# Layer norms in eight chunks, and the experts' sums turned back one chunk later

## The edit

In the layer norm, statistics, aggregation, power, scaling and copy are issued per chunk of four tiles, with the statistics three chunks ahead of the scaling on VectorE. GpSimd raises four columns at a time, and clears the earlier stages' semaphores behind the last power. VectorE scales the first two tiles of a chunk, ScalarE the other two, by an activation whose bias is -mean * rstd, a new small VectorE operation. In the experts, the transposes of a chunk's sum stand behind the make of the next chunk's unit 3, and the addition to `resid` ahead of VectorE's work for unit 4; the first chunk (for VectorE the first batch of two) is issued outside the loop.

```diff
--- before.py
+++ after.py
@@ -221,11 +221,14 @@
         mv = sb("mv", [P, 2 * NT])
         rstd = sb("rstd", [P, NT])
         power = sb("power", [P, NT])
+        offset = sb("offset", [P, NT])
         xh = [sb(f"xh{i}", [P, CH]) for i in range(2)]
-        stats_step, mv_ready, pow_set, rstd_ready = sem("ss"), sem("mv"), sem("pw"), sem("rs")
-        xh_ready, t_ready, t_copied = sem("xh"), sem("tr"), sem("tc")
+        stats_step, mv_ready, pow_set, eased, rstd_ready, offset_ready = sem("ss"), sem("mv"), sem("pw"), sem("ea"), sem("rs"), sem("of")
+        low_ready, high_ready, t_ready, t_copied = sem("xl"), sem("xh"), sem("tr"), sem("tc")
         resid, hT, mod, ps = g["resid"], g["hT"], g["mod"], g["ps"]
         mv3 = mv[:, :].rearrange("p (t two) -> p t two", two=2)
+        own = lambda c: slice(c * TPC, (c + 1) * TPC)
+        HALF = TPC // 2
         with nc.Block() as block:
             @block.sync
             def _(sp):
@@ -235,54 +238,93 @@
             @block.gpsimd
             def _(pool):
                 nc.gpsimd.memset(power[:, :], -0.5).then_inc(pow_set, 1)
+                pool.wait_ge(pow_set, 1)
+                for c in range(NCH):
+                    pool.wait_ge(mv_ready, c + 1)
+                    nc.gpsimd.tensor_scalar(rstd[:, own(c)], mv3[:, own(c), 1], LN_EPS, None, ALU.add).then_inc(eased, 1)
+                    pool.wait_ge(eased, c + 1)
+                    nc.gpsimd.tensor_tensor(rstd[:, own(c)], rstd[:, own(c)], power[:, own(c)], ALU.pow).then_inc(rstd_ready, 1)
 
                 for s in spent:
                     pool.sem_clear(s)
-                pool.wait_ge(pow_set, 1)
-                pool.wait_ge(mv_ready, 1)
-                nc.gpsimd.tensor_scalar(rstd[:, :], mv3[:, :, 1], LN_EPS, None, ALU.add).then_inc(pow_set, 1)
-                pool.wait_ge(pow_set, 2)
-                nc.gpsimd.tensor_tensor(rstd[:, :], rstd[:, :], power[:, :], ALU.pow).then_inc(rstd_ready, 1)
 
             @block.vector
             def _(dve):
-                dve.wait_ge(g["x_loaded"], 16 * B)
-                for t in range(NT):
-                    nc.vector.bn_stats(stats[:, 6 * t:6 * t + 6], resid[:, t * E:(t + 1) * E]).then_inc(stats_step, 1)
-                dve.wait_ge(stats_step, NT)
-                for t in range(NT):
-                    last = nc.vector.bn_aggr(mv[:, 2 * t:2 * t + 2], stats[:, 6 * t:6 * t + 6])
-                last.then_inc(mv_ready, 1)
-                dve.wait_ge(rstd_ready, 1)
-                for c in range(NCH):
+                def measure(c):
+                    if c % 2 == 0:
+                        dve.wait_ge(g["x_loaded"], 16 * B)
+                    for t in range(c * TPC, (c + 1) * TPC):
+                        last = nc.vector.bn_stats(stats[:, 6 * t:6 * t + 6], resid[:, t * E:(t + 1) * E])
+                    last.then_inc(stats_step, 1)
+
+                def collect(c):
+                    dve.wait_ge(stats_step, c + 1)
+                    for t in range(c * TPC, (c + 1) * TPC):
+                        last = nc.vector.bn_aggr(mv[:, 2 * t:2 * t + 2], stats[:, 6 * t:6 * t + 6])
+                    last.then_inc(mv_ready, 1)
+
+                def move(c):
+                    dve.wait_ge(rstd_ready, c + 1)
+                    nc.vector.scalar_tensor_tensor(offset[:, own(c)], mv3[:, own(c), 0], -1.0, rstd[:, own(c)],
+                                                   ALU.mult, ALU.mult).then_inc(offset_ready, 1)
                     if c >= 2:
                         dve.wait_ge(t_ready, c - 1)
-                    for j in range(TPC):
+                    for j in range(HALF):
                         t = c * TPC + j
                         last = nc.vector.tensor_scalar(xh[c % 2][:, j * P:(j + 1) * P], resid[:, t * E:(t + 1) * E],
                                                        mv[:, 2 * t:2 * t + 1], rstd[:, t:t + 1], ALU.subtract, ALU.mult)
-                    last.then_inc(xh_ready, 1)
+                    last.then_inc(low_ready, 1)
+
+                measure(0)
+                measure(1)
+                collect(0)
+                measure(2)
+                collect(1)
+                for c in range(NCH):
+                    if c + 3 < NCH:
+                        measure(c + 3)
+                    if c + 2 < NCH:
+                        collect(c + 2)
+                    move(c)
 
             @block.tensor
             def _(pe):
                 for c in range(NCH):
-                    pe.wait_ge(xh_ready, c + 1)
+                    pe.wait_ge(low_ready, c + 1)
                     if c >= 2:
                         pe.wait_ge(t_copied, c - 1)
                     for j in range(TPC):
+                        if j == HALF:
+                            pe.wait_ge(high_ready, c + 1)
                         last = nc.tensor.transpose(ps[:, c % 2, j * P:(j + 1) * P], xh[c % 2][:, j * P:(j + 1) * P],
                                                    g["ident"][:, :])
                     last.then_inc(t_ready, 1)
 
             @block.scalar
             def _(act):
-                for c in range(NCH):
+                def move(c):
+                    act.wait_ge(offset_ready, c + 1)
+                    if c >= 2:
+                        act.wait_ge(t_ready, c - 1)
+                    for j in range(HALF, TPC):
+                        t = c * TPC + j
+                        last = nc.scalar.activation(xh[c % 2][:, j * P:(j + 1) * P], resid[:, t * E:(t + 1) * E], ACT.Identity,
+                                                    bias=offset[:, t:t + 1], scale=rstd[:, t:t + 1])
+                    last.then_inc(high_ready, 1)
+
+                def keep(c):
                     b = c // (S // CH)
                     sc, sh = mod_col(layer, scale, b), mod_col(layer, shift, b)
                     act.wait_ge(t_ready, c + 1)
                     at = c * CH + pad * (b + 1)
                     nc.scalar.activation(hT[:, at:at + CH], ps[:, c % 2, :], ACT.Identity,
                                          bias=mod[:, sh:sh + 1], scale=mod[:, sc:sc + 1]).then_inc(t_copied, 1)
+
+                move(0)
+                for c in range(NCH):
+                    if c + 1 < NCH:
+                        move(c + 1)
+                    keep(c)
     for s in spent:
         nc.release_semaphore(s)
 
@@ -1045,6 +1087,7 @@
         y = sb("y", [P, CH])
         NU = NP_ + 1
         BG, BU, BW, BY, BT = 0, 2, 4, 6, 7
+        TURN_AT = 3
         made, gated, upped, used, downed = sem("ma"), sem("ga"), sem("up"), sem("us"), sem("do")
         y_ready, y_copied, y_turned, y_added = sem("yr"), sem("yc"), sem("yt"), sem("ya")
 
@@ -1079,17 +1122,27 @@
                         nc.tensor.matmul(ps[:, BY, :], L0F(w, "bd", NE), exact_T[:, bass.ds(c * CH, CH)], start=False,
                                          stop=True).then_inc(y_ready, 1)
 
-                with pe.Fori(0, NCH) as c:
-                    for u in range(NU):
-                        make(c, u)
-                        if u:
-                            down(c, u - 1)
-                    down(c, NU - 1)
+                def turn(c):
+
                     pe.wait_ge(y_copied, c + 2)
                     pe.wait_ge(y_added, c + 1)
                     for j in range(TPC):
                         last = nc.tensor.transpose(ps[:, BT, j * P:(j + 1) * P], y[:, j * P:(j + 1) * P], g["ident"][:, :])
                     last.then_inc(y_turned, 1)
+
+                def chunk(c, later):
+                    for u in range(NU):
+                        make(c, u)
+                        if later and u == TURN_AT:
+                            turn(c - 1)
+                        if u:
+                            down(c, u - 1)
+                    down(c, NU - 1)
+
+                chunk(0, False)
+                with pe.Fori(1, NCH) as c:
+                    chunk(c, True)
+                turn(NCH - 1)
 
             @block.scalar
             def _(act):
@@ -1109,10 +1162,18 @@
                 dve.sem_inc(y_copied, 1)
                 dve.sem_inc(y_added, 1)
                 dve.sem_inc(y_turned, 1)
-                with dve.Fori(0, B) as b:
+
+                def add(c):
+                    dve.wait_ge(y_turned, c + 2)
+                    r = resid[:, bass.ds(c * CH, CH)]
+                    nc.vector.tensor_tensor(r, r, ps[:, BT, :], ALU.add).then_inc(y_added, 1)
+
+                def batch(b, later):
                     for half in range(2):
                         c = b * 2 + half
                         for u in range(NU):
+                            if u == TURN_AT + 1 and (half or later):
+                                add(c - 1)
                             s, n = u % 2, (P if u < NP_ else NI)
                             bias = L0F(w, "bu")[:, u:u + 1] if u < NP_ else L0F(w, "bu_s", NI)
                             dve.wait_ge(gated, c * NU + u + 1)
@@ -1130,9 +1191,11 @@
                         dve.wait_ge(y_turned, c + 1)
```

(8 more changed lines are left out.)

## What the kernel has to compute

```python
h = layernorm(x) * (1 + ca) + sa;  x = x + ga * attention(h)          # layer 0
h = layernorm(x) * (1 + cb) + sb;  x = x + gb * experts(h)
h = layernorm(x) * (1 + ca) + sa;  x = x + ga * state_space(h)        # layer 1, its own modulation
h = layernorm(x) * (1 + cb) + sb;  x = x + gb * local_transformer(h)

def layernorm(x, eps=1e-5):            # over the last axis, 128 wide
    return (x - mean(x)) / sqrt(var(x) + eps)

def experts(h):                        # h: (4096, 128), w_full: (4096, 32), top 8 of 32 kept
    shared = (silu(h @ Wg_s + bg_s) * (h @ Wu_s + bu_s)) @ Wd_s + bd_s
    gate, up = silu(einsum(h, Wg) + bg), einsum(h, Wu) + bu
    return shared + einsum(w_full, einsum(gate * up, Wd) + bd)
```

## Where the time went without the edit

| What | Value |
|---|---|
| median of 3 runs (lowest to highest) | 2825.13 us (2823.86 to 2831.29) |
| the profiled execution's own time | 2828.16 us |
| span of its profile | 2826.3 us |
| mean granted TensorE clock | 0.94 of full speed |
| TensorE matmul busy | 2342.5 us (83%) |
| VectorE busy | 1932.1 us (68%) |
| ScalarE busy | 1334.3 us (47%) |
| GpSimd busy | 966.8 us (34%) |

### One profiled run, no edit

How to read it: one execution, slowest core, us unless ns; L and a number is a source line. 1 busy time by engine, 2 the same in 40 slices (tenths; PEclk the granted TensorE clock), 3 DMA queues, 4 the chain that set the end, 5 groups by cost and what they waited for, 6 DMA issues and landing times. The chain is left out here.

```text
span 2826.3 us, 45571 instructions
## 1 busy us (share of the span) xinstructions
PE 2342.5 (83%) x14122; PEld 1155.5 (41%) x14170; DVE 1932.1 (68%) x2984; ACT 1334.3 (47%) x2845; POOL 966.8 (34%) x791
## 2 busy tenths in 40 slices
PE   6499999998489999968577777766999887999877
PEld 3134444443333333323123232323666543666643
DVE  6777777773544444458898889876888634888833
ACT  3256666666232222225554545534666523666622
POOL 3411111110200000023666666645666323666511
PEclk9799999999689999989799999987999998999999
DMA  4400000000000000000000000010111100111101
GB/s 142 96 13 27 26 23 23 23 26 4 12 0 0 0 0 0 0 0 1 0 1 0 1 0 0 0 59 18 31 28 31 24 0 5 31 28 32 28 4 30
DMA packets 45029, 54.17 MB, mean 19 GB/s; under 512 B 8400, under 2 KB 36048, under 8 KB 44496
## 3 DMA queue, kind: packets, MB, share of 16 engines
q1 hardware_dynamic: 44880, 52.26, 6.8%
HBM read 25.63 MB, written 9.44 MB: 12 GB/s over the span
## 5 line engine op out<-in xcount | busy, mean ns | idle before, releaser
L786 DVE TENSOR_REDUCE at_pm<-ps 128x1 f32<-128x512 f32 (+3 forms) x768 | 391.8, 553 | 126.2 <-PE ps L617 79.9
L753 ACT ACTIVATE at_p<-ps 128x512 f32<-128x512 f32 (+3 forms) x768 | 350.2, 488 | 193.3 <-PE ps L639 145.8
L1493 POOL TENSOR_TENSOR sc_seen<-hT 128x1024 f32<-128x1024 f32 x128 | 301.0, 2352 | 186.6 <-DVE hT L1549 150.6
L1549 DVE TENSOR_TENSOR_SCAN hT<-sc_decay,ps 128x1024 f32<-128x1024 f32 x128 | 292.6, 2286 | 19.3 <-ACT sc_decay L1457 13.5
L1394 PE MATMUL ps<-sc_seen,ident 128*128 128x512 f32 x512 | 263.6, 639 | 36.7 <-POOL sc_seen L1493 26.9
L617 PE MATMUL ps<-at_k,at_q 125*128 125x512 bf16 (+3 forms) x768 | 252.1, 331 | 42.9 <-DMA at_k<-qk_parts 34.6
L1103 ACT ACTIVATE mi_gate<-ps,w_odd 128x512 f32<-128x512 f32 (+1 forms) x136 | 93.4, 687 | 331.5 <-PE ps L1062 315.3
L636 PE MATMUL ps<-at_q,at_k 128*128 128x512 bf16 (+3 forms) x720 | 234.6, 327 | 17.3 <-ACT at_p L753 6.9
L1462 ACT ACTIVATE hT<-ps 128x1024 f32<-128x1024 f32 x128 | 131.0, 1023 | 221.3 <-POOL sc_seen L1493 128.7
L1870 ACT ACTIVATE la_p<-ps,la_nm 128x128 f32<-128x128 f32 x512 | 182.0, 381 | 112.8 <-DVE la_nm L1928 112.8
L1120 DVE SCALAR_TENSOR_TENSOR mi_up<-ps,w_odd,mi_gate 128x512 f32<-128x512 f32 x128 | 96.1, 751 | 183.5 <-ACT mi_gate L1103 183.5
(11 more groups left out here) (287 smaller groups left out, 4880.1 us busy)
## 6 DMA issues: line engine op xcount, KB each, us to landing
la_vs<-la_v SPq DMA_DIRECT2D x128, 128.0 KB, 2.3
qk_parts<-pj_piece SPq DMA_DIRECT2D x56, 128.0 KB, 2.4
w_odd<-in_w_l1f SPq DMA_DIRECT2D x1, 4361.0 KB, 13.4
at_k<-qk_parts SPq DMA_DIRECT2D x32, 128.0 KB
w_odd<-in_w_l0f SPq DMA_DIRECT2D x1, 3313.5 KB, 15.8
at_q<-qk_parts SPq DMA_DIRECT2D x32, 96.0 KB
resid<-in_x SPq DMA_DIRECT2D x4, 512.0 KB, 7.4
at_q<-qk_parts SPq DMA_DIRECT2D x32, 64.0 KB
```

Of the source, the lines that this page charges most:

```text
L753: nc.scalar.activation(probs[pv_of(c, kt) % 3][:, h, lo:CH], ps[:, BANK_S2 + u % 2, 0:CH - lo], ACT.Exp, scale=HD0 ** -0.5).then_inc(p_rea ...
L786: nc.vector.tensor_reduce(part_max[side][:, c, h * TPC + qt % TPC, k0 // CH:k0 // CH + 1], ps[:, BANK_S1 + u % SCORES, 0:n], axis=AX.X, op ...
L1493: nc.gpsimd.tensor_tensor(seen[n % 2][:, :], state[n % 2], c_rows[n % 2], ALU.mult).then_inc(weighed, 1)
L1549: nc.vector.tensor_tensor_scan(state[n % 2], decay[n % 2][:, :], flat(BANK_PUSH), 0.0, ALU.mult, ALU.add).then_inc(scanned, 1)
```

## Expected

With stages starting and ending at block boundaries, VectorE's work was to set a norm's length and TensorE's idle time the experts' boundary cost. Sum: 2825 - 29 (norms) - 20 (experts) = 2776 us, range 2762 to 2793 us.

## On the chip

The kernel now needs 1.7% less time.

The kernel took 2776.68 us (median of four runs, 2773.93 to 2781.14), against 2824.86 us before (four runs on the same chip): ratio 0.9826, 95% interval 0.9806 to 0.9846, or 48.2 us between the medians. The span of the profiled execution is 2773.7 us, 52.6 us shorter than that of before.

A forecast was written before the change was run, and what follows sets the result against it.

The forecast's parts named there:

- 18 us for a norm: Each layer norm, cut by chunk: about 18 us instead of 25.2 us, 7.3 us less, four times: 29 us.
- 14.3 us of work: Layer norm, VectorE: statistics, aggregation and half the scaling stay with it, about 14.3 us.
- 2 us of switches between groups: Layer norm, VectorE: switches between groups add about 2 us to its work.
- 1.7 us of tail: End of a layer norm: the last half chunk, transposes and copy add some 1.7 us.
- 1.35 us a chunk: Layer norm: four-column power with small addition, 1.35 us a chunk, 10.8 us for eight, mostly beneath VectorE's work.
- semaphore clears: Layer norm: the clears, now behind the last power, were expected to fit in the norm's tail.
- seven boundaries of 2.9 us each: Experts, between chunks: TensorE idles less, 2.9 us gained at each of seven boundaries, 20 us; the last chunk's turn stays.
- The one boundary that it was read from: Experts before: last pair starts 1171.63 us, next chunk's first 1174.60 us at half clock, first down projection 1180.96 us.
- hedged on the clock after: Experts' boundary: 3.9 us gained if the clock holds at 2.4 GHz, about 1.5 us if it still falls.
- 3.9 less 0.6: Experts' boundary, clock holding: first down projection 3.9 us sooner, less 0.6 us for the turning placed inside the chunk.
- The way to slower: Layer norms: small steps wait on each other, 32 us a norm, costing 27 us; end near 2850 us; slower, chance 0.02.
- time saved in a norm comes straight off the end: Around the change every stage starts and ends at a block boundary, so savings in norms or expert loop shorten the kernel.

## Review

### Why the prediction was right, and where its steps missed

The total, 2776 us forecast and 2776.68 measured, is closer than its steps are: the norms gained 2.6 us more than forecast and the experts 1.3 us less, and within a norm two mis-sized terms nearly cancel. That the two agree to 1 us is luck: the four runs of the change spread over 7.2 us, and the two profiles differ by 52.6 us where the medians differ by 48.2.

**The main cause, in the norms.** The four layer norms shrank from 102.05 to 70.45 us, 31.6 us of the 52.6 us between the two profiles. The cause is the overlap: statistics, power and scaling of different chunks now run side by side, where before VectorE and ScalarE stood behind one power of 5.46 us over 32 columns and behind all statistics. With the overlap alone, all scaling on VectorE, a norm lasted 19.1 us against 25.5 before; with the split alone, one power for all, 27.1 us. So the split by itself costs 1.6 us a norm, and gains 1.5 us only on top of the overlap.

**The length of a norm.** The prediction had 18 us for a norm, 7.3 us less: measured 17.6 us, 7.9 us less. Its parts were mis-sized. It took VectorE for the engine that sets the end: 14.3 us of work, 2 us of switches between groups, and 1.7 us of tail for the last half chunk, its transposes and its copy. The 2 us of switches did not show: VectorE was through 14.3 us after its first instruction. The tail was 3.05 us (735.27 to 738.32 us), since ScalarE had then most of a copy, two scalings and two more copies to do; the sum had no term for the copies of the chunks before the last.

By the Trainium skill, "VectorE: DVE Perf Modes", section "The TRN2 errata — SBUF-src ops pay a fixed extra latency per instruction", an operation from SBUF carries a larger fixed cost on ScalarE than on VectorE (224 against 58 cycles); an estimate from its table, with no perf mode counted, is 0.29 us for a 128-column scaling on ScalarE and 0.19 us on VectorE. The order agrees with this trace, and the durations here are longer: four in a row took 1.65 us on ScalarE and 1.11 us on VectorE in the kernel with the split and one power.

**The power over four columns and the clears.** 1.35 us a chunk were forecast for power and small addition; the powers of one norm start 1.33 to 1.62 us apart, and one power took 1.07 us on average, 6% more than the 1.007 us of a power of the same size elsewhere in the kernel before, from which the forecast was made. The semaphore clears that now stand behind the last power did not delay the end: the next stage starts 0.26 us after ScalarE's last copy, before and after. Both steps held.

**The experts.** The prediction had 20 us, seven boundaries of 2.9 us each; the stretch lost 18.7 us, 18.2 us of it from the first boundary to the last. The step that missed is the size of one boundary. The one boundary that it was read from showed a first pair of 2.07 us, and the prediction took every boundary of before to be like that one and hedged on the clock after. In fact the clock had fallen to 1.2 GHz at five of the seven before, and held at all seven after (first pairs of 1.46 to 2.07 us against 1.12 to 1.13 us). A fallen boundary recurred after 54.0 to 54.35 us and became 51.2: 3.0 us, 15.1 us for the five. A clean one recurred after 52.6 us and became 50.9 to 51.2: 1.4 to 1.7 us, 3.1 us for the two. With the clock holding, the prediction's own figure of 3.9 less 0.6, 3.3 us, is near the 3.0 of a fallen one.

**What the boundary cost is, shown.** With only TensorE's wait for VectorE's scaled sum put back into the changed kernel, and the transposes left at their new place, the kernel took 2795.26 us and the experts' stretch 478.4 us, all that the experts' part had gained; six of seven boundaries fell. So the cost is TensorE's idle time itself, 1.10 to 1.33 us a boundary, and the fall of the clock that followed it at most of them: together 18.6 us of the time. The transposes still cost 0.43 us a chunk and are not what made the boundary dear.

The Trainium skill, "TensorE: Matmul & The Clock Gate", section "Part 1: The HAM clock gate", puts it that "the default state is throttled, and activity releases the throttle". These runs agree: that wait brought the fall back at six boundaries of seven, and each time the clock was up again within the next chunk, while TensorE went on with matmuls (pairs of 1.02 us).

**The way to slower.** The rival, small steps that wait for each other at 4 us a chunk, did not come about: a chunk passes every 1.62 us or less, and VectorE shows no idle time until its statistics are through.

**What the untouched stages did.** Causal attention gave 2.7 us back and the state-space and local stages gained 5.3 us, without a change in their code. The prediction held that time saved in a norm comes straight off the end; that missed by what attention gave back. Most of it has a row: the projection's first eight matmuls took 6.00 us behind the shorter norm and 3.67 us before, where TensorE now leaves the norm at the low clock. The row is not the whole account: with all scaling left to VectorE those eight took 3.67 us, and attention still lasted 689.7 us. The 5.3 us lie within what the same code varies by from profile to profile.

### What to carry to other kernels

A reduction, a small power and a scaling that stand one behind the other over the whole tensor are worth cutting by chunk, so that the slow engine's short steps hide beneath the statistics; giving half of the scaling to another engine paid here only when the first engine then had something else to do, so time both halves of that choice separately. Where an accumulated sum goes through another engine and back to TensorE, put the return inside the next chunk's work, where TensorE has matmuls to run: the idle time was paid twice here, once as it stands and, at most boundaries, once in the clock. Count the boundaries of a profile before sizing one of them, since a single row may be a fallen one.

### What the runs showed of the hardware that was not expected

TensorE's clock fell behind short idle times. It was at 1.2 GHz behind two of some 0.7 and 1.2 us at five or six of seven boundaries, though in the chunk before TensorE had idled only once more, 0.6 us at the first down projection; with the later of the two filled it still fell at two of seven. With the later removed it fell at none of seven (the change, its experts' part alone, the change with one power) or at one (the change with all scaling on VectorE, 52.84 us there). Which boundary falls differs from profile to profile of nearly the same code, and so does the time: filling the gap added work and made the kernel faster by 0.35% to 0.72%.

The overlapped norm keeps TensorE at the low clock to its end: a pair of its transposes takes 0.63 to 0.69 us throughout, where the last pairs of a norm before took 0.38 to 0.45 us. Inside the norm this costs little, as ScalarE sets the end and waits 0.11 us for the last transposes. Behind it the low clock is carried on. In the eight profiles, the next stage's first eight matmuls behind the first and the third norm took 3.67 us in all seven cases where the norm's last pair took 0.38 us, and 5.28 to 6.24 us in all nine where it took 0.63 to 0.69 us.
